# Query projection of the second attention in token rows, masks of the first attention on VectorE, and the first transfer in four pieces

### What does this kernel compute?

```python
def reference(...):
    x = _layernorm(x + _L0_attn_ref(x, ...))   # 16 heads of 16, causal, relu(scores + 0.1) normalised by its sum
    x = _layernorm(x + _L0_ffn_ref(x, ...))    # Hadamard, gate and up (1024), silu, Hadamard, down
    x = _layernorm(x + _L1_attn_ref(x, ...))
    x = _layernorm(x + _L1_ffn_ref(x, ...))    # silu(gate) * up (1024), down
    return x

def _L0_attn_ref(x, Wq, Wk, Wv, Wo):
    q, k, v = (proj(Wq), proj(Wk), proj(Wv))
    scores = einsum('bhqd,bhkd->bhqk', q, k) * scale
    w = where(causal, relu(scores - ATTN_THRESHOLD), 0.0)
    w = w / (sum(w, axis=-1, keepdims=True) + EPS)
    out = einsum('bhqk,bhkd->bhqd', w, v)
    return einsum('btc,oc->bto', out, Wo)

def _L1_attn_ref(x, w_qkv, w_out, q_norm_w, k_norm_w):
    # 32 query heads of 64, 8 key heads, a window of 64 tokens
    q, k, v = split(einsum('bsd,od->bso', x, w_qkv))
    q, k = _rms_norm(q, q_norm_w), _rms_norm(k, k_norm_w)
    q, k = _rope(q, k, PAST_LENGTH)
    scores = einsum('bhqd,bhkd->bhqk', q, repeat(k, 4)) * scale + sliding_mask
    attn = einsum('bhqk,bhkd->bhqd', softmax(scores), repeat(v, 4))
    return einsum('bso,do->bsd', attn.reshape(b, s, q_size), w_out)
```

### What does the change do?

- Q of the second attention is projected with tokens in partitions, two units (8 heads) in one bank. Its squares are summed by VectorE's reduction, rotation and the inverse norm go by rows as for K, and four transposes for each pair, and a copy on ScalarE, bring it into the layout that the scores read.
- x and the Q and K weights of the first attention arrive in four transfers instead of two, the Q part first.
- The product that masked the own keys is left out, and `mask_own` and `mask_halo` multiply the weights by the mask on VectorE.
- LN_EPS enters the variance in the aggregation, as one more group of statistics set once, and the normalised rows of the own tokens are written in two halves, of which the first releases the first transpose.
- 8 warm-up products at the start instead of 12, and new orders of the steps and of the banks on every engine.

```diff
--- before.py
+++ after.py
...
 FRONT_VECTOR = (
-    ("q0", 0), ("constants",), ("k0", 1), ("relu", 0, 0, 1), ("relu", 0, 0, 3), ("relu", 0, 1, 1), ("relu", 0, 1, 3),
-    ("v0", 1), ("relu", 1, 0, 1), ("relu", 1, 0, 3), ("relu", 0, 2, 1), ("relu", 0, 2, 3), ("relu", 0, 3, 1),
-    ("relu", 0, 3, 3), ("relu", 1, 2, 1), ("relu", 1, 2, 3), ("relu", 1, 1, 1), ("relu", 1, 1, 3), ("relu", 1, 3, 1),
-    ("relu", 1, 3, 3), ("turn0", 0), ("turn0", 1), ("ln_stats", 0, 0), ("ln_stats", 0, 1), ("ln_rows", 0, 0),
-    ("ln_rows", 0, 1), ("xt_first", 0), ("xt_first", 1), ("hada", 1),)
+    ("constants",), ("q0", 0), ("k0", 1), ("relu", 0, 0, 1), ("relu", 0, 0, 3), ("relu", 0, 3, 1), ("relu", 0, 3, 3),
+    ("relu", 1, 0, 1), ("relu", 1, 0, 3), ("mask_own", 0), ("relu", 0, 2, 1), ("relu", 0, 2, 3), ("mask_halo", 0),
+    ("v0", 1), ("relu", 0, 1, 1), ("relu", 0, 1, 3), ("relu", 1, 2, 1), ("relu", 1, 2, 3), ("mask_halo", 1),
+    ("relu", 1, 1, 1), ("relu", 1, 1, 3), ("relu", 1, 3, 1), ("relu", 1, 3, 3), ("mask_own", 1), ("turn0", 0),
+    ("turn0", 1), ("ln_stats", 0, 0), ("ln_stats", 0, 1), ("ln_rows", 0, 0), ("ln_rows", 0, 1), ("xt_first", 0),
+    ("xt_first", 1), ("hada", 1),)
...
-WARM = (12, 5)
...
+WARM = (8, 5)
...
+        w_k = first[:, :, 0:C]
+        w_q = first[:, :, C + T:2 * C + T]
+        early_at = C + T - NA
...
 
-                load_wait(pe, f"first_{kb}")
+                load_wait(pe, f"first_q{kb}")
+                if which == "k0":
+                    load_wait(pe, f"first_k{kb}")
                 if kb == 0:
...
                 banks = [claim(("scores0", m, kb, g), FRONT_BANKS["scores0"][m][kb][g]) for g in range(4)]
                 n = NA if kb < TT - 1 else OWN
-                if kb == TT - 1:
-                    pe.wait_ge(mask0_set, 2)
-                    for o, _ in banks:
-                        nc.tensor.matmul(o[:, 0:2 * n], eye[:],
-                                         later_keys[:].rearrange("p (a q) -> p a q", a=1).to_broadcast([P, 2, P]),
-                                         start=True, stop=False, skip_group_check=True)
...
             def pv0(m, kb):
...
                 emptied(pe, ("v0", kb // 2), *[("scores0", m, kb, g) for g in range(4)])
                 if kb == TT - 2:
                     pe.wait_ge(masked, m + 1)
+                if kb == TT - 1:
+                    pe.wait_ge(own_masked, m + 1)
...
             def xt_first(w, kb):
 
-                emptied(pe, ("y", 0, w))
+                if w and kb == 0:
+                    pe.wait_ge(rows_half, 1)
+                else:
+                    emptied(pe, ("y", 0, w))
                 o, done = claim(("xt", 1, w, kb), FRONT_BANKS["xt_first"][w][kb])
...
             def xt(layer, w):
-                emptied(pe, ("y", layer - 1, w))
                 for kb in range(KB):
+                    if kb == 0:
+                        pe.wait_ge(rows_half, 2)
+                    else:
+                        emptied(pe, ("y", layer - 1, w))
                     o, done = claim(("xt", layer, w, kb))
...
-            def q1(u):
-
-                if u == 0:
+            def q1(p):
+
+                if p == 0:
                     emptied(pe, ("xt", 2, 1))
-                if u % 4 == 0:
-                    load_wait(pe, f"q1_{u // 4}")
-                o, done = claim(("q1", u), BANKS["q1"][u])
-                for z in range(2):
-                    for kb in range(KB):
-                        mm = nc.tensor.matmul(o[:, z * OWN:(z + 1) * OWN], w_q1[:, u, kb, z, :], x2[:, kb, HALO:NA],
-                                              start=kb == 0, stop=kb == KB - 1)
+                if p % 2 == 0:
+                    load_wait(pe, f"q1_{p // 2}")
+                o, done = claim(("q1", p), BANKS["q1"][p])
+                for kb in range(KB):
+                    mm = nc.tensor.matmul(o, x2[:, kb, HALO:NA], w_q1[:, p, kb, :], start=kb == 0, stop=kb == KB - 1)
                 mm.then_inc(done, 1)
...
-            def sums_q(u):
-
-                pe.wait_ge(q_summed, u + 1)
-                o, done = claim(("sums_q", u), BANKS["sums_q"][u])
-                nc.tensor.matmul(o[:, 0:4], square_sum[:, u % 2, :], row_group, start=True, stop=True).then_inc(done, 1)
+            def turn_q(p):
+
+                pe.wait_ge(q_roped, p + 1)
+                o, done = claim(("turn_q", p), BANKS["turn_q"][p])
+                for b in range(4):
+                    mm = nc.tensor.transpose(o[:, b * P:(b + 1) * P],
+                                             parts_q[:, p % 2, 0].rearrange("p z h i -> p (z h i)")[:, b * P:(b + 1) * P], ident)
+                mm.then_inc(done, 1)
 
...
                 banks = [claim(("scores1", u, r), r) for r in range(REP)]
                 if u == 0:
                     emptied(pe, ("turn_k", 0), ("turn_k", 1))
-                pe.wait_ge(q_roped, u + 1)
+                emptied(pe, ("turn_q", u // 2))
...
-                load(first[:, kb], f"first_{kb}", dram["first"][:, kb])
+                load(first[:, kb, early_at:], f"first_q{kb}", dram["first"][:, kb, early_at:])
+                load(first[:, kb, 0:early_at], f"first_k{kb}", dram["first"][:, kb, 0:early_at])
...
-            def squares_q(u):
-                if u >= 2:
-                    act.wait_ge(q_summed, u - 1)
-                o, _ = take(act, ("q1", u))
-                nc.scalar.activation(squares[:, u % 2, :, :].rearrange("p z t -> p (z t)"), o[:, 0:2 * OWN],
-                                     ACT.Square).then_inc(q_squared, 1)
+            def squares_q(p):
+                if p >= 2:
+                    act.wait_ge(q_eps, p - 1)
+                o, _ = take(act, ("q1", p))
+                nc.scalar.activation(squares[:, p % 2].rearrange("p h z i -> p z h i"),
+                                     o.rearrange("p (z h i) -> p z h i", z=2, h=8), ACT.Square).then_inc(q_squared, 1)
+
+            def turn_q(p):
+                o, done = take(act, ("turn_q", p))
+                nc.scalar.copy(qt[:, 2 * p:2 * p + 2].rearrange("p u z t -> p z u t"),
+                               o.rearrange("p (z u t) -> p z u t", z=2, u=2)).then_inc(done, 1)
...
+            def mask_own(m):
+
+                emptied(dve, *[("scores0", m, TT - 1, g) for g in range(4)])
+                w = wt[:, m, TT - 1, :, :, HALO:NA].rearrange("p g a q -> p (g a) q")
+                nc.vector.tensor_tensor(w, w, tri.rearrange("p (a q) -> p a q", a=1).to_broadcast([P, 8, OWN]),
+                                        ALU.mult).then_inc(own_masked, 1)
+
+            def mask_halo(m):
+
+                load_wait(dve, "early")
+                emptied(dve, *[("scores0", m, TT - 2, g) for g in range(4)])
+                w = wt[:, m, TT - 2, :, :, 0:HALO].rearrange("p g a q -> p (g a) q")
+                nc.vector.tensor_tensor(w, w, tri_halo.rearrange("p (a q) -> p a q", a=1).to_broadcast([P, 8, HALO]),
+                                        ALU.mult).then_inc(masked, 1)
...
             def ln_stats(layer, w):
 
+                if layer == 0:
+                    dve.wait_ge(eps_set, 2)
                 filled(dve, ("y", layer, w))
                 if w:
-                    link(nc.vector.bn_stats(stats[:], ps[:, 7, 0:C]))
-                    link(nc.vector.bn_aggr(mv[:, 1, :], stats[:]))
+                    link(nc.vector.bn_stats(stats[:, 0, :], ps[:, 7, 0:C]))
+                    nc.vector.bn_aggr(mv[:, 1, :], stats[:].rearrange("p h s -> p (h s)")).then_inc(ln_var, 1)
                 else:
                     link(nc.vector.bn_stats(stats_halo[:, 0, :], ps[:, 6, 0:P]))
                     nc.vector.tensor_copy(stats_halo[0:HALO, 1, :], stats_halo[HALO:P, 0, :])
                     link(nc.vector.tensor_copy(stats_halo[HALO:P, 1, :], stats_halo[0:HALO, 0, :]))
-                    link(nc.vector.bn_aggr(mv[:, 0, :], stats_halo[:].rearrange("p h s -> p (h s)")))
-                nc.vector.tensor_scalar(var_eps[:, w:w + 1], mv[:, w, 1:2], LN_EPS, None, ALU.add).then_inc(ln_var, 1)
+                    nc.vector.bn_aggr(mv[:, 0, :], stats_halo[:].rearrange("p h s -> p (h s)")).then_inc(ln_var, 1)
...
             def ln_rows(layer, w):
                 dve.wait_ge(ln_rstd, ln_no[layer, w])
                 o, done = take(dve, ("y", layer, w))
-                nc.vector.tensor_scalar(rows[w], o[:, 0:C if w else P], mv[:, w, 0:1], rstd[:, w:w + 1],
+                cut = P if w and layer < 3 else 0
+                if cut:
+                    nc.vector.tensor_scalar(rows[w][:, 0:cut], o[:, 0:cut], mv[:, w, 0:1], rstd[:, w:w + 1],
+                                            ALU.subtract, ALU.mult).then_inc(rows_half, 1)
+                nc.vector.tensor_scalar(rows[w][:, cut:], o[:, cut:C if w else P], mv[:, w, 0:1], rstd[:, w:w + 1],
                                         ALU.subtract, ALU.mult).then_inc(done, 1)
 
...
             def centre(w):
+                dve.wait_ge(ln_var, ln_no[1, w])
```

(108 more changed lines are left out.)

161 lines of the change are left out of this document (68 added, 93 removed), and 16 rows, old and new, of tables (FRONT_TENSOR, TENSOR_ORDER).

### Where does the old version spend its time?

The page is one execution under the profiler, slowest core; times in us unless marked ns, Lnnn a source line. Parts: engine busy times, 40 slices in busy tenths (PEclk is TensorE's granted clock), DMA queues, the critical chain, the costliest instruction groups (busy, mean ns, idle before and its releaser), DMA issues.

```text
span 117.2 us, 2692 instructions; the slowest of 8 cores (114.2 to 117.2 us)
## 1 busy us (share of the span) xinstructions
PE 103.8 (89%) x999; PEld 74.5 (64%) x999; DVE 57.0 (49%) x194; ACT 54.9 (47%) x159; POOL 46.3 (40%) x55
## 2 busy tenths in 40 slices
PE   6879999938999779999999997999999999499950
PEld 2235664414645369999658576787877887299920
DVE  5003536433254612243356999999897502322131
ACT  4004354533673652212615173999999846121100
POOL 1000069999920980000014989985663000100010
PEclk9999999999999999999999999999999999999999
DMA  1899899999999998200000000000000000000001
GB/s 21 196 282 316 268 358 316 318 342 333 338 324 350 305 364 322 87 0 0 0 0 0 6 0 0 0 6 3 6 3 6 3 0 0 0 6 0 0 0 45
DMA packets 2461, 14.41 MB, mean 123 GB/s; under 512 B 272, under 2 KB 656, under 8 KB 1296
## 3 DMA queue, kind: packets, MB, share of 16 engines
q1 hardware_dynamic: 2448, 14.24, 38.0%
HBM read 14.11 MB, written 0.13 MB: 122 GB/s over the span
## 4 chain that ended last, share of the span: by engine, by line
PE 53%; issue 15%; DMA 11%; POOL 8%; DVE 6%; ACT 2%; SPq 2%; POOLq 1%; DVEq 0%; ACTq 0%
DMA down_tree<-in_down 11%; PE psum L533 9%; POOL down_tree L1106 7%; PE psum L663 6%; PE psum L567 4%; PE psum L648 4%; PE psum L625 3%; PE psum L519 3%; DVE scores_bounded L1061 3%; PE psum L634 3%; PE psum L436 3%; PE psum L544 2%; PE psum L553 2%; SPq L692 2%; PE psum L578 2%
## 5 line engine op out<-in xcount | busy, mean ns | idle before, releaser
L1119 POOL TENSOR_TENSOR ln_rstd<-ln_var_eps,minus_half 128x1 f32<-128x1 f32 x6 | 3.3, 550 | 46.7 <-DVE ln_var_eps L949 46.7
L1106 POOL TENSOR_TENSOR down_tree<-down_tree 128x512 f32<-128x512 f32 x12 | 15.0, 1272 | 14.9 <-DMA down_tree<-in_down 14.7
L761 ACT ACTIVATE weights_t<-psum,minus_threshold 128x384 f32<-128x384 f32 (+1 forms) x16 | 8.1, 553 | 10.2 <-PE psum L421 10.2
L849 ACT ACTIVATE probs<-scores_bounded,minus_max 128x128 f32<-128x128 f32 x32 | 12.5, 393 | 0.0
L533 PE MATMUL psum<-x_t_hadamard,ug 128*128 128x192 f32 x64 | 11.5, 328 | 0.4 <-ACT x_t_hadamard L799 0.4
L924 DVE TENSOR_SCALAR weights_t<-psum 128x384 f32<-128x384 f32 (+1 forms) x16 | 7.6, 519 | 8.6 <-PE psum L421 8.5
L533 PEld LDWEIGHTS psum<-x_t_hadamard,ug 128*128 128x128 f32 x64 | 10.6, 190 | 1.0 <-ACT x_t_hadamard L799 0.7
L1061 DVE CUSTOM_DVE_ANT_0 scores_bounded<-psum,tables,rms_inverse_q 128x128 f32<-128x128 f32 x32 | 9.3, 345 | 1.2 <-PE psum L625 0.9
L1149 POOL TENSOR_TENSOR rms_inverse_q<-sums_q,minus_half 128x4 f32<-128x4 f32 x8 | 8.2, 1030 | 3.1 <-DVE sums_q L1052 3.1
L567 PEld LDWEIGHTS psum<-x_t_layer,w_q 128*128 128x128 f32 x64 | 7.9, 191 | 1.7 <-issue 1.5
L567 PE MATMUL psum<-x_t_layer,w_q 128*128 128x128 f32 x64 | 8.8, 281 | 0.0
(11 more groups left out here) (138 smaller groups left out, 199.2 us busy)
## 6 DMA issues: line engine op xcount, KB each, us to landing
ug<-in_ug SPq DMA_DIRECT2D x2, 1024.0 KB, 15.8
w_q<-in_w_q SPq DMA_DIRECT2D x2, 1024.0 KB, 24.2
w_out<-in_wout SPq DMA_DIRECT2D x1, 2048.0 KB, 31.9
ug<-in_ug SPq DMA_DIRECT2D x1, 2048.0 KB, 16.6
x_t_and_w_qk<-in_first SPq DMA_DIRECT2D x2, 512.0 KB, 6.8
down_tree<-in_down SPq DMA_DIRECT2D x1, 1024.0 KB, 12.6
w_kv<-in_w_kv SPq DMA_DIRECT2D x1, 1024.0 KB, 20.5
down<-in_down SPq DMA_DIRECT2D x1, 1024.0 KB, 32.4
```

The costliest lines, as they stand in the source:

```text
L761: nc.scalar.activation(wt[:, m, kb, g, :, NA - n:NA], o[:, 0:2 * n].rearrange("p (a q) -> p a q", a=2), ACT.Relu, bias=bias0[:]).then_inc( ...
L849: e = nc.scalar.activation(pr[:, u % 3, r, :], sm[:, u % 3, r, :], ACT.Exp, bias=negm[:, u, r:r + 1], scale=-1.0, accum_out=psum1[:, u, r: ...
L1106: nc.gpsimd.tensor_tensor(o[:, :, z, :, cols], a[:, :, 0, :, cols], a[:, :, 1, :, cols], ALU.subtract if z else ALU.add).then_inc(tree_don ...
```

### How long did it take before?

| | |
|---|---|
| Time, median of 3 runs | 119.03 us (118.6 to 131.54) |
| Profiled execution, its own time | 118.94 us |
| Its span, slowest core | 117.2 us (the 8 cores: 114.2 to 117.2) |
| TensorE busy | 103.8 us (89%) |
| VectorE busy | 57.0 us (49%) |
| ScalarE busy | 54.9 us (47%) |
| GpSimd busy | 46.3 us (40%) |
| Moved by DMA | 14.41 MB |

### What was predicted before the run?

TensorE was taken to set the pace in the first attention and be almost full in the second, with VectorE at 9.50 of 10 us; 119.0 - 2.8 - 0.6 + 0.6 = 116.2 us, range 113.8 to 118.6.

### What happened to the run time?

Change in run time: +5.9%.

| | before | after |
|---|---|---|
| Time, median (of the first 3 and of 4 runs) | 119.03 us (118.6 to 131.54) | 126.27 us (125.82 to 136.05) |
| Profiled execution, its own time | 118.94 us | 125.82 us |
| Its span, slowest core | 117.2 us | 123.9 us |
| TensorE busy | 103.8 us | 105.4 us |
| VectorE busy | 57.0 us | 65.0 us |

The ratio of the times is 1.0588, with a 95% interval of 1.0524 to 1.0653. It leaves out executions in which the cores of one die run longer at a lower clock, such as those of 131.54 and 131.76 us before and of 136.05 us after. The changed kernel is 5.9% slower, about 7 us, where 116.2 us was forecast.

The account below looks back on a forecast made before the run.

Parts of the forecast that it names:

- gain of 2.8 us in the first attention: First attention: GpSimd mask wait and TensorE mask products (1.2 us) go, VectorE masking mostly hides, first transfer lands earlier; 2.8 us off.
- 0.6 us in the normalisations: Normalisations: epsilon addition (0.15 us plus its link) leaves four of them, rows released by halves; 0.6 us gained where exposed.
- the 0.6 us left exposed in the second attention: Second attention: added VectorE and ScalarE work partly moves ahead where ScalarE is idle; 0.6 us of loss remains.
- reductions of 0.69 us: Second attention: VectorE gets four 128x512 reductions for Q's sums, 0.69 us each.
- copies of 0.58 us: Second attention: ScalarE gets four copies of 0.58 us each, for a little saved on squares.
- 1.9 us to VectorE: Second attention: four reductions, less four of the eight small additions, give VectorE about 1.9 us more.
- 1.6 us and one more turn and copy: Second attention: ScalarE gets about 1.6 us more, and the first scores wait for one more turn and copy.
- called no limit: Second attention: GpSimd loses its sums of squares and was not the limit.
- The way to slower that the prediction named: Second attention: VectorE limits, costing 4 us with ScalarE and later scores; front gains only 1.5; about 121.5 us, chance 0.07.
- TensorE's sums and transposes are even: Second attention: 16 sum instructions (2.7 us busy) go, 16 transposes, half of 32 taking 4.9 us, come: even.
- The wait of 1.76 us: First attention: TensorE's one real gap, before the third product, waiting for GpSimd's halo mask; 1.76 us, to disappear.
- four masking passes of "about 4 us": First attention: masks on VectorE take about 4 us at 0.69 us per 512 elements; half idle there, so most hides.

### Why was the prediction wrong?

The forecast was a gain of 2.8 us in the first attention and 0.6 us in the normalisations, against a loss of 0.6 us in the second attention: 116.2 us in all. The kernel is 1.0588 of before.

**The main cause is VectorE's queue between the Q and K projections and the first bounds of the second attention.** From the statistics to those bounds it took 13.89 us before and 19.03 us after, on every core. With only the Q path changed the kernel was at 1.0558 of before; with everything changed but the Q path, at 1.0038. The 5.14 us split in two; a run shows the first part, and the second is added up from the starts in a trace:

- 2.40 us are VectorE held by GpSimd. Three VectorE passes that read and write SBUF (a sum of 128x256, and two additions of 128x8) took 1.37, 0.75 and 1.17 us while GpSimd's sum of Q's rotated parts ran. With that sum cut to 1 of 32 elements, and VectorE's work unchanged, they took 0.43, 0.23 and 0.23 us, the bounds came 2.40 us earlier and the kernel was at 1.0293.
- The other 2.74 us are VectorE's own work. By the starts in the trace of that same run, three reductions with their additions take 2.57 us where the old additions took 0.51, and three pairs are rotated ahead of the first bounds (3.60 us) where four single units were (2.44 us); 0.5 us of holding that the kernel before had in its own small additions (0.41 and 0.53 us for sums of K, 0.23 us each here) goes off. That is 2.57 - 0.51 + 3.60 - 2.44 - 0.5 = 2.72 us. With the reductions taken over 4 of 64 elements the bounds came 1.78 us earlier and the kernel was at 1.0352.

**Q's longer way to the first scores is close behind.** The first scores ended 13.74 us after the statistics before and 17.41 us after; the bounds need them too. With the bounds put ahead of the third pair's rotation and sums, 2.99 us of VectorE's work, they came only 1.46 us earlier, and VectorE waited 1.45 us for the scores. So VectorE's queue came last by about 1.45 us, and with the third pair out of the way the bounds were still 3.7 us late. About half of the scores' delay is VectorE's again: K was normalised 13.55 us after the statistics and not 11.75. The other 1.9 us lie behind that, where Q's transposes, their copy on ScalarE and, in TensorE's list, the fourth pair's projection (1.98 us) now stand ahead of the scores; which of these sets it was not run.

**The step of the prediction that failed is the 0.6 us left exposed in the second attention.** In its place the traces show 5.14 us to the first bounds, and 6.05 us over the attention of the median core (41.12 to 47.17 us). The parts were mostly right: reductions of 0.69 us (0.68 measured), copies of 0.58 us (0.58 measured). The prediction added 1.9 us to VectorE, which the trace of before showed busy for 9.50 of 10 us (70 to 80 us of the span), and 1.6 us and one more turn and copy to the way of the scores, and then let most of it hide, part of it by moving ahead to where ScalarE is idle. VectorE was not idle there: it works almost without a gap from 5 us after the statistics to the first bounds, so its added work had nowhere to go. The 1.9 us were also counted over the whole stage (four reductions less four additions) and not over what stands ahead of the first bounds, where a third pair, needed by units 4 and 5 only, was put as well. The one more turn and copy were named, but the scores came 3.7 us later for it and for VectorE's queue together. And GpSimd was called no limit, since it loses its sums of squares (busy 46.3 us before, 40.5 after); its sums of rotated parts became wider, 128x512 and not 128x256, and what they hold up isn't in its own busy time.

The way to slower that the prediction named, VectorE as the real limit of the second attention together with ScalarE's copies and the longer way to the first scores, is what happened in kind. Its price for it, 4 us, was too small for the 6.05 us measured, since it had no term for VectorE held by GpSimd; with that holding gone the attention was 2.4 us longer than before (43.51 us). And it had a chance of 0.07.

**TensorE's clock added to it on some cores.** From the first bounds to the statistics after the attention the changed kernel took 26.87 to 28.91 us, before 27.23 us on all cores. On three cores the mean granted clock from 78 to 92 us was 1.00; on the five others 0.76 to 0.88, that is, for a part of it 1.2 and not 2.4 GHz, after TensorE had been busy for 6.5 to 7.8 of the 10 us from 70 to 80 (9.2 to 9.6 before). The three cores that kept the full clock had been busy for 6.6 to 8.1 us there, so that busy time doesn't tell the two groups apart. With the reductions short, or with GpSimd's sum short, this stretch was 26.66 and 26.89 us on every core of the traced execution; with only the Q path changed, and the bounds as late as in the changed kernel, it was 28.07 to 29.01 us on all eight. So about 1.3 us of the median core's loss went with the late bounds; why three cores were spared stays open. On full clock the stretch is 0.35 us shorter than before, which fits the forecast that TensorE's sums and transposes are even, though more of the work now stands ahead of the bounds.

**The gain of 2.8 us in the first attention did not come.** With the Q path as before and all the rest changed, the kernel is at 1.0038 of before. The wait for GpSimd's mask and the mask products (1.2 us) did go, but from the first scores to the row sums it took 1.2 to 1.4 us more. Two terms were mis-sized. The wait of 1.76 us was that of the slowest core; the other seven had 0 to 1.42 us, and a new wait of 1.40 to 1.53 us for the last mask of the own keys came on all eight. And four masking passes of "about 4 us" that hide in an engine that is half idle took 5.3 to 6.8 us, since GpSimd's tree ran on through them, and the last stood alone between the last eviction and the last product. With the own-key masks cut to 8 of 128 columns the kernel was at 0.9966 of before, 0.7% less; even the short masks were held by the tree on most cores, so that is not their whole price. The first scores came 0.7 to 1.0 us later on the median core than before, but with the front of before and only the Q path changed they came 0.8 us later as well (11.77 and 11.00 us), so this isn't shown to be a cost of the change. What else is in the missing gain was not taken apart.

**The normalisations' gain was not measured by itself.** The epsilon additions and the released halves are in the stretches from the row sums to the feed-forward product (10.79 to 10.04 us, with the new places of the down products in it), to the second block's statistics (14.00 to 13.93) and to the end (4.23 to 4.05): about 1.0 us together, where 0.6 was said. The last two gave 0.25 us of it.

### What carries over to other kernels?

Count an engine's new work where it stands in its queue, ahead of the first thing that others wait for, and not over the stage: an engine busy for 9.5 of 10 us there has nowhere to put 2 us. Then look for the path that comes second: here the scores were only 1.45 us behind VectorE's queue. When work goes from one engine to another, look at what the third will run beside it: GpSimd's additions of 128x512 held VectorE's passes from SBUF to SBUF for as long as they overlapped, however small those were. A gap read on the slowest core isn't every core's gap. And before a step is moved in one engine's list, follow its bank and the other engines' lists; moving the first bounds ahead here made the kernel 1.116 of before.

### What did the runs show of the hardware?

- An addition of 128x8 on VectorE took 0.23 us, and 0.75 or 1.17 us when GpSimd's addition of 128x512 had begun before it; it then ended 0.02 or 0.03 us after GpSimd's. The held time stands in the profile as busy time of VectorE, so the 9.89 of 10 us that VectorE was busy from 70 to 80 held about 2.4 us of waiting. Beside such a GpSimd addition a reduction (0.68 us), the bounds, which read PSUM (0.34 us each), and a reciprocal of 128x4 (0.17 us) kept their length, and so did GpSimd's addition beside the reduction (1.27 us). The Trainium skill, "SBUF — State Buffer", section "Who interferes with whom", gives this as a rule: a VectorE instruction with two SBUF inputs contends with a GpSimd instruction that reads SBUF, one in a mode that uses both ports contends with GpSimd too, and whichever issued first has the shared ports for the whole instruction while the other stands. The traces here agree for GpSimd's additions, but not for its powers (the inverse roots of the sums of squares). A VectorE pass with two SBUF inputs, 128x512, kept its 0.68 us though GpSimd's power of 128x4, 1.01 us long, had begun 0.66 us before it and outlasted its start by 0.35 us; it did so on all eight cores (GpSimd's spans are rough in the profile, but its next pass began only at 69.45):

```profile
68.47 1.01 POOL L1143 TENSOR_TENSOR rms_inverse_k_halo<-sums_k_halo,minus_half 128x4 f32<-128x4 f32 x1
```
```profile
69.13 0.68 DVE L1041 TENSOR_TENSOR roped_k<-rope_parts_k 128x512 f32<-128x512 f32 x1
```

- The masks showed the holding too, and its order. GpSimd's tree ran beside all four (15.8 to 33.8 us of the slowest core). Where the mask started first it kept its length and GpSimd's piece grew: 128x1024 in 1.22 us and 128x512 in 0.69 us, beside pieces of 2.33 and 1.79 us. Where a piece had started first the mask grew, to 2.17 and 1.46 us. A mask of 128x64 took 1.28 us beside the tree and 0.23 us when it was done. GpSimd's pieces took 1.52 us in the mean, 1.27 before.
- TensorE's lower clock did not rise again with the first products after a wait: in the kernel with the first bounds moved ahead of the third pair the granted clock of the slowest core stood at 0.50 from 80 to 96 us, through 7.13 busy us of the first 10.
